# Third stacks prepared during the mixture, and the mixture's results copied out of PSUM by ScalarE and added to the residual late in group 2

## The chip, the cores and the metric

The kernel runs on one core of one Trainium2 chip. The metric is the device time of one execution in microseconds (us). Engines are named as in the profile: PE is TensorE (PEld its weight loads), DVE VectorE, ACT ScalarE, POOL GpSimd, SP SyncE; SPq and ACTq are the queues from which DMAs are issued.

## What is computed

One transformer layer on 1024 tokens of 256 channels: the input is normalised; a causal attention of 16 heads and a mixture of 8 experts (two per token) both read the normalised input; both results are added to the input.

```python
x = L0_attn_x
xn = _layernorm(x, axis=-1)
x = x + _L0_attn_ref(xn, ...) + _L0_ffn_ref(xn, ...)

# attention: 16 heads of 16 channels, causal
scores = jnp.einsum('bhqd,bhkd->bhqk', Qf, Kf) / jnp.sqrt(D)
probs = jax.nn.softmax(jnp.where(causal, scores, -jnp.inf), axis=-1)
out = jnp.einsum('bhqk,bhkd->bhqd', probs, V)

# mixture: every expert on every token, weighted by cw (zero but for the top two)
a = jax.nn.silu(g) * u
expert_out = jnp.einsum('tef,efd->ted', a, down_w)
y = jnp.einsum('ted,te->td', expert_out, cw) * SCALE
```

## The kernel before

The instructions of each engine stand in a fixed order, written out by hand; engines meet at semaphores. The program has three parts. A preparation normalises the input, projects it to queries, keys and values and splits fp32 numbers into a high and a low part. Then comes the **mixture**, 16 steps f = 0 to 15 (8 experts, two halves of the tokens each, list `MIXU`). Then come four **groups** of four heads of attention, g = 0 to 3, with 12 slots each (`ATTU`: a half of the queries and a tile of 128 keys). The residual lives in `xs`.

In a mixture step TensorE makes gate and up (L1041), ScalarE a tanh (L604), VectorE two products (L791, L798), GpSimd the product with the token weights `cwb` (L468, `act_t`), VectorE a cast to the high part (L805, `act_hi`), GpSimd the low part (L473, `act_lo`). Two steps later TensorE multiplies by the down weights (L1053); these sums stay in PSUM banks 2 to 5 (`MIXB`) over all steps. In even steps GpSimd also splits an expert's weights ahead of the product (L451, L452). `cwb` has three buffers; SP issues the broadcast for step f when step f-3 has been multiplied (`spread_weight`, L354).

For attention the queries and keys of a group are gathered by DMA into a **stack**, `qst[g % 3]` and `kst[g % 3]`, twelve loads from SP's queue (`load_stack`). A stack's query part must first hold zeros and its key part ones outside the loaded rows. The third stack, index 2, shares memory with buffers of the preparation and the mixture (`early` and `late`), so that GpSimd clears it only once the last down matmul is done (`late_free`, `clear_stack(2)`). SP then loads it. In group 1 GpSimd clears `qst[0]` again for group 3, and SP loads that.

The softmax's row maxima are found ahead: TensorE makes scores of the group after (L1019, `row_scores`) into banks 7, 0 and 1, and VectorE reduces them (L817, L822). In a group TensorE makes scores (L1091), ScalarE exponentiates them into `prob` (L622), GpSimd sets what lies above the diagonal to zero (L483, semaphore `kept`), and TensorE multiplies by the values (L1108) into bank 5. After each half ScalarE copies that bank (L611, `oraw`), and VectorE and GpSimd turn, weigh and turn it back (L887, L491 to L497, L924, `onrm`).

At the hand-over from mixture to attention VectorE adds the four banks of the mixture to `xs` (L868, semaphore `mix_done`). The first scores write banks 2, 3 and 4, and wait for that; the first values write bank 5 and wait for all four adds, four exponentials and two selects.

Of the kernel before, what the change touches and what calls it, by code (L numbers as in the profile page):

```python
# [23 lines left out]
P = 128  # L24
# [104 lines left out]

def thirds(items):
    items, n = list(items), len(items)
    return [items[n * k // 3:n * (k + 1) // 3] for k in range(3)]
# [44 lines left out]
def block_kernel(nc, x, small, w_qk, w_vr, w_pj, w_exp, out):  # L178
    with ExitStack() as ctx:
# [34 lines left out]
        with ExitStack() as early:  # L214
            def eb(name, shape, dt=F32):
                return sb(name, shape, dt, early)
            wqk_raw = eb("wqk_raw", [P, CC, 2 * C])
            wvr_raw = eb("wvr_raw", [P, CC, C + E])
            warm = eb("warm", [P, HALF], BF16)
            pj_raw = eb("pj_raw", [P, G, C])  # L220
            cwT = wqk_raw[0:E, :, :].rearrange("e k c -> e (k c)")
            wT = [eb(f"wT_{n}", [P, CC, 3 * C + E], F32R) for n in ("hi", "lo")]
            eraw = eb("eraw", [P, 4, 2 * C + C])
            egu = [[eb(f"gate_up_{n}{b}", [P, 2 * C], F32R) for n in ("hi", "lo")] for b in range(2)]
            edn = [[eb(f"down_{n}{b}", [P, C], F32R) for n in ("hi", "lo")] for b in range(3)]
            act_t = [eb(f"act_t{b}", [P, HALF]) for b in range(3)]
            act_s = [[eb(f"act_{n}{b}", [P, HALF], F32R) for n in ("hi", "lo")] for b in range(2)]
            cwb = [eb(f"cwb{b}", [P, HALF]) for b in range(3)]
        with ExitStack() as late:
            def lb(name, shape, dt=F32):  # L230
                return sb(name, shape, dt, late)
            qst.append(lb("q_stack2", [P, GH, T], F32R))
            kst.append(lb("k_stack2", [P, GH // 2, T], F32R))
            prob = [lb(f"prob{b}", [P, GH, HALF]) for b in range(3)]
            oraw = [lb(f"oraw{b}", [P, HALF]) for b in range(2)]
# [40 lines left out]
        act_w, act_hi, act_lo, down_mm = (sem(n) for n in ("act_w", "act_hi", "act_lo", "down_mm"))  # L276
        mix_done = sem("mix_done")
        max_mm, max_used, mx_done, negm_done = (sem(n) for n in ("max_mm", "max_used", "mx_done", "negm_done"))
# [25 lines left out]
        def _(sp):  # L304
# [27 lines left out]
            def load_stack(g, parts=range(3)):  # L332

                for i in parts:
                    for r in range(2):
                        load_q(g, i, r)
                        load_k(g, i, r)

            def load_row(g):

# [27 lines left out]
            for f in range(3, len(MIXU)):  # L368
# [5 lines left out]
                if f == 8:  # L374
                    load_experts(3)
            load_row(0)
            late_free(sp)
            sp.wait_ge(stack_set, 3)
            load_stack(2)
            for g in range(1, G):  # L380
                load_row(g)
                if g + 2 < G:
                    sp.wait_ge(stack_set, 3 + g)
                    load_stack(g + 2)
# [8 lines left out]
        def _(pool):  # L393
            def ones_stack(b):

                pool.memset(kst[b][:, :, :].bitcast(F32), 1.0).then_inc(stack_set, 1)

            def clear_stack(b):

                pool.memset(qst[b][:, :, :].bitcast(F32), 0.0)  # L400
                pool.memset(kst[b][:, :, :].bitcast(F32), 1.0).then_inc(stack_set, 1)
# [61 lines left out]
            for f, (e, hf) in enumerate(MIXU):  # L463
# [6 lines left out]
                if f == len(MIXU) - 1:  # L470
                    break
                pool.wait_ge(act_hi, f + 1)
                pool.tensor_tensor(act_s[f % 2][1][:, :], act_t[f % 3][:, :], act_s[f % 2][0][:, :],  # L473
                                   ALU.subtract).then_inc(act_lo, 1)
            late_free(pool)
            clear_stack(2)

# [22 lines left out]
            def place_output(m):  # L500
# [3 lines left out]
                if m == 4:  # L504
                    pool.wait_ge(stack_in[3], 16 * STACK_DMAS)
                pool.tensor_copy(o_s[g][:, hf * HALF:(hf + 1) * HALF], onrm[m % 2][:, :]).then_inc(o_done, 1)

            for n in range(G * NATT):
                if n == NATT:
                    pool.wait_ge(st_mm, entries_before(NATT))  # L510
                    pool.wait_ge(stack_set, 3)
                    pool.memset(qst[0][:, :, :].bitcast(F32), 0.0).then_inc(stack_set, 1)
                    pool.wait_ge(stack_set, 4)
                if on_diagonal(n):
# [17 lines left out]
        def _(act):  # L532
# [72 lines left out]
            def evacuate(n):  # L605
# [5 lines left out]
                nc.scalar.activation(oraw[m % 2][:, :], PVB[:, :], ACT.Copy).then_inc(o_out, 1)  # L611

            late_free(act)
            for g in range(G):
# [16 lines left out]
        def _(dve):  # L631
# [214 lines left out]
            for f in range(len(MIXU)):  # L846
# [15 lines left out]
                if turns(-1, f):  # L862
                    join_max(0)
            dve.wait_ge(res_in, 16)
            for b in range(4):
                dve.wait_ge(down_mm, len(MIXU) - 1 + b // 2)
                r = xs[:, 2 * b:2 * b + 2, :].rearrange("p t c -> p (t c)")
                nc.vector.tensor_tensor(r, r, MIXB[b][:, :], ALU.add).then_inc(mix_done, 1)  # L868

# [68 lines left out]
            for g in range(G):  # L938
                for i in range(NATT):
# [11 lines left out]
                    if turns(g, i):  # L951
                        join_max(g + 1)
            add_out(0)
            add_out(1)
# [5 lines left out]
        def _(pe):  # L960

            def keep_warm(n):

                for _ in range(n):
                    nc.tensor.matmul(bank[7][:, :], warm[:, 0:P], warm[:, :], start=True, stop=True)

# [43 lines left out]
            def row_scores(g, i):  # L1010

                qt, k0, wc, w, piece, heads = MAXU[i]
                if i == 0:
                    pe.wait_ge(stack_in[g], 16 * STACK_DMAS)
                before = MAX_BANK[g * NMAX + i][1]
# [183 lines left out]
```

## Time and profile before

| | us |
|---|---|
| median of 3 runs (255.04 to 256.8) | 255.84 |
| the profiled execution's own time | 258.25 |
| its span, first to last instruction | 256.4 |
| PE busy | 238.0 (93%) |
| DVE busy | 174.9 (68%) |
| POOL busy | 125.9 (49%) |
| ACT busy | 115.9 (45%) |

Matmuls are pipelined, so a slice in which PE is busy throughout need not be full. The busy share is a mean over parts with different limits. What follows is read from the stretch around 116 to 147 us, where the mixture ends and group 0 begins, and from the mixture between 50 and 100 us.

### The profile page before, as it was taken

The numbers are of one execution on the slowest core, as the hardware profiler recorded it, in microseconds if no ns is written. First come the engines' busy times: TensorE is split into PE (matmuls) and PEld (weight loads), VectorE is DVE, ScalarE is ACT, GpSimd is POOL, SyncE is SP. The second block draws the span as 40 slices with busy tenths as digits, with TensorE's granted clock in tenths as the row PEclk, the third lists the DMA queues.
The fourth block names the chain that finished last, engine by engine and source line by source line (L and its number), as shares of the span: only waits on it lengthen the run. The fifth ranks groups of instructions, "written<-read, shape, count | busy, mean of one in ns | idle before, by whom it ended". The sixth has DMA issues, their size and how long they took to land.

```text
span 256.4 us, 4016 instructions
## 1 busy us (share of the span) xinstructions
PE 238.0 (93%) x1359; PEld 158.2 (62%) x1359; DVE 174.9 (68%) x515; ACT 115.9 (45%) x235; POOL 125.9 (49%) x171
## 2 busy tenths in 40 slices
PE   8769999899999999999879999999999999999981
PEld 2349876688788888787536545555555453566541
DVE  2995765477777677885938998899988992116043
ACT  2147854220220302000326657676575678785830
POOL 8268962947585575744651623556104460263100
PEclk9989999999999999999958999999999999999999
DMA  6922049977931103100069100591000000001102
GB/s 200 403 75 106 0 79 227 255 144 125 175 154 42 57 27 82 45 1 3 1 98 133 17 4 1 82 144 26 5 3 0 0 0 9 0 0 51 33 4 83
DMA packets 6982, 18.55 MB, mean 72 GB/s; under 512 B 1704, under 2 KB 2216, under 8 KB 6064
## 3 DMA queue, kind: packets, MB, share of 16 engines
q1 hardware_dynamic: 6368, 17.57, 30.4%
q10 hardware_dynamic: 592, 0.71, 0.8%
q8 instruction: 11, 0.18, 0.3%
q14 instruction: 11, 0.09, 0.1%
HBM read 10.77 MB, written 1.08 MB: 46 GB/s over the span
## 4 chain that ended last, share of the span: by engine, by line
PE 54%; DVE 19%; POOL 7%; DMA 5%; ACT 5%; issue 4%; SPq 4%; DVEq 0%; ACTq 0%
PE banks L1108 12%; PE banks L1091 10%; PE banks L1041 10%; PE banks L1019 10%; DVE banks L822 6%; PE banks L1053 5%; DVE mx L817 4%; PE banks L1127 3%; DMA k_stack<-kT_hi 3%; DMA xs<-in_x 2%; ACT prob L622 2%; PE banks L1001 2%; SPq L323 2%; ACT act_t L604 1%; POOL q_stack L457 1%
## 5 line engine op out<-in xcount | busy, mean ns | idle before, releaser
L622 ACT ACTIVATE prob<-banks 128x512 f32<-128x512 f32 (+2 forms) x160 | 77.4, 558 | 43.9 <-PE banks L1091 43.6
L1019 PE MATMUL banks<-k_stack,q_stack 128*128 128x512 f32 (+3 forms) x192 | 63.2, 363 | 2.8 <-DMA k_stack<-kT_hi 1.0
L822 DVE CUSTOM_DVE_ANT_0 banks<-banks,mask_w 128x128 f32<-128x128 f32 (+3 forms) x128 | 59.5, 511 | 2.9 <-PE banks L1019 2.4
L1091 PE MATMUL banks<-q_stack,k_stack 128*128 128x512 f32 (+2 forms) x160 | 59.7, 411 | 0.2 <-DVE xs L868 0.2
L483 POOL TENSOR_SCALAR_AFFINE_SELECT prob<-prob 128x256 f32<-128x256 f32 x64 | 25.2, 406 | 56.5 <-ACT prob L622 55.9
L1091 PEld LDWEIGHTS banks<-q_stack,k_stack 128*128 128x128 f32 x160 | 29.1, 191 | 33.0 <-ACT prob L622 22.3
L817 DVE TENSOR_REDUCE mx<-banks 128x1 f32<-128x512 f32 x64 | 41.7, 683 | 7.2 <-PE banks L1019 7.0
L1108 PE MATMUL banks<-prob,v_aug 128*32 128x512 f32 (+3 forms) x384 | 42.0, 510 | 2.7 <-issue 1.8
L1019 PEld LDWEIGHTS banks<-k_stack,q_stack 128*128 128x128 f32 x192 | 35.4, 193 | 13.6 <-DVE mx L822 5.1
L473 POOL TENSOR_TENSOR act_lo<-act_t,act_hi 128x512 fp32r<-128x512 f32 x15 | 19.3, 1288 | 27.5 <-DVE act_hi L805 27.5
L604 ACT ACTIVATE act_t<-banks 128x512 f32<-128x512 f32 x16 | 9.6, 598 | 46.1 <-PE banks L1041 46.0
L1041 PE MATMUL banks<-xnT_hi,gate_up_hi 128*128 128x512 f32 x64 | 25.6, 401 | 0.3
L1041 PE MATMUL banks<-xnT_hi,gate_up_lo 128*128 128x512 f32 x64 | 25.2, 394 | 0.0
L1041 PE MATMUL banks<-xnT_lo,gate_up_hi 128*128 128x512 f32 x64 | 25.2, 394 | 0.0
L791 DVE SCALAR_TENSOR_TENSOR act_t<-act_t,banks 128x512 f32<-128x512 f32 x16 | 11.0, 687 | 19.3 <-ACT act_t L604 19.3
L468 POOL TENSOR_TENSOR act_t<-act_t,cwb 128x512 f32<-128x512 f32 x16 | 20.7, 1292 | 5.9 <-DMA cwb<-cw_scratch 5.9
L1053 PE MATMUL banks<-down_hi,act_hi 128*128 128x256 f32 x64 | 18.3, 285 | 0.7 <-POOL act_lo L473 0.4
L1053 PE MATMUL banks<-down_lo,act_hi 128*128 128x256 f32 x64 | 18.1, 283 | 0.0
L1053 PE MATMUL banks<-down_hi,act_lo 128*128 128x256 f32 x64 | 18.1, 282 | 0.0
L822 DVE DVE_READ_ACCUMULATOR2_ANT mx<- 128x1 f32 x128 | 17.8, 139 | 0.0
L1108 PEld LDWEIGHTS banks<-prob,v_aug 128*32 128x32 f32 x384 | 7.8, 109 | 15.5 <-issue 7.2
L887 DVE STREAM_TRANSPOSE oturn<-oraw 128x512 f32<-128x512 f32 x7 | 5.0, 712 | 13.6 <-ACT oraw L611 13.6
(152 smaller groups left out, 342.7 us busy)
## 6 DMA issues: line engine op xcount, KB each, us to landing
cwb<-cw_scratch SPq DMA_DIRECT2D x16, 256.0 KB, 3.6
eraw<-in_w_exp SPq DMA_DIRECT2D x4, 768.0 KB, 8.1
q_stack<-qT_hi SPq DMA_DIRECT2D x16, 128.0 KB, 4.5
k_stack<-kT_hi SPq DMA_DIRECT2D x16, 128.0 KB, 5.2
xs<-in_x SPq DMA_DIRECT2D x1, 1024.0 KB, 4.6
q_stack<-qT_lo SPq DMA_DIRECT2D x8, 128.0 KB, 5.2
k_stack<-kT_lo SPq DMA_DIRECT2D x8, 128.0 KB, 5.4
xs<-in_x SPq DMA_DIRECT2D x3, 256.0 KB, 4.9
```

The source lines that it names most:

```text
L468: pool.tensor_tensor(act_t[f % 3][:, :], act_t[f % 3][:, :], cwb[f % 3][:, :], ALU.mult).then_inc(act_w, 1)
L473: pool.tensor_tensor(act_s[f % 2][1][:, :], act_t[f % 3][:, :], act_s[f % 2][0][:, :], ALU.subtract).then_inc(act_lo, 1)
L483: pool.affine_select(out=part, in_=part, compare_op=ALU.is_ge, fill=0.0, base=0, pattern=[[0, 2], [1, P]], channel_multiplier=-1).then_inc ...
L604: nc.scalar.activation(act_t[f % 3][:, :], GATEB[:, :], ACT.Tanh, scale=0.5).then_inc(th_done, 1)
L622: nc.scalar.activation(prob[n % 3][:, heads[0]:heads[-1] + 1, 0:w], STB[s % 4][:, 0:len(heads) * w].rearrange("p (h q) -> p h q", h=len(he ...
L817: ins = nc.vector.tensor_reduce(mx[g % 2][:, piece, slot(heads[0]), qt:qt + 1], max_bank(g, i)[:, 0:w], AX, ALU.max)
L822: ins = nc.vector.tensor_tensor_reduce(src, src, mask_w[:, HALF - w:HALF], 1.0, MASKED, ALU.add, ALU.max, mx[g % 2][:, piece, slot(hh), qt ...
L1019: ins = nc.tensor.matmul(max_bank(g, i)[:, j * wc:(j + 1) * wc], qst[g % 3][:, slot(hh), qt * P:(qt + 1) * P], kst[g % 3][:, hh // 2, k0:k ...
L1041: ins = nc.tensor.matmul(b[:, :], egu[e % 2][a][:, at + c * P:at + (c + 1) * P], xnT[z][:, c, hf * HALF:(hf + 1) * HALF], start=(c == 0 an ...
L1053: ins = nc.tensor.matmul(MIXB[tt // 2][:, (tt % 2) * C:(tt % 2 + 1) * C], act_s[f % 2][a][:, t * P:(t + 1) * P], edn[e % 3][z][:, :], star ...
L1091: nc.tensor.matmul(STB[s % 4][:, 0:len(heads) * w].rearrange("p (h q) -> p h q", h=len(heads)), kst[g % 3][:, heads[0] // 2, kt * P:(kt + ...
L1108: ins = nc.tensor.matmul(PVB[hh * PAD:(hh + 1) * PAD, q0 - hf * HALF:HALF], vaug[:, kt, g * GH + hh, :], prob[n % 3][:, hh, 0:w], start=(k ...
```

## The change

GpSimd clears `qst[2]` in four quarters behind mixture steps 3 to 6 and fills `kst[2]` behind step 7. To make room the tile `warm` is widened, so that these two stacks now lie over buffers that are read for the last time in the preparation or in steps 2 and 3. SP waits for this in front of its broadcast for step 9 and issues the twelve loads of stack 2 behind the broadcasts for steps 9, 10 and 11. For group 3 GpSimd's second clearing of `qst[0]` is gone: two DMAs copy rows of zeros over the rows that held the maxima (`clear_rows`), and SP issues them and the twelve loads when all score matmuls of group 0 have been issued.

ScalarE copies the four mixture banks into a new tile `mixed` and signals `mix_done`; VectorE adds `mixed` to `xs` in the last two slots of group 2.

```diff
-            warm = eb("warm", [P, HALF], BF16)
+            warm = eb("warm", [P, HALF + 416], BF16)
...
+            mixed = lb("mixed", [P, 4, HALF])
...
+            def clear_rows(g):
+                for r in range(2):
+                    at, clear = r * HEADROWS + STK, (1 - r) * HEADROWS + STK
+                    sp.dma_start(qst[g % 3][at:at + 2, 2 * r:2 * r + 2, :].bitcast(F32),
+                                 qst[g % 3][clear:clear + 2, 2 * r:2 * r + 2, :].bitcast(F32)).then_inc(stack_in[g], 16)
...
                 if f == 8:
                     load_experts(3)
+                    sp.wait_ge(stack_set, 3)
+                if 9 <= f < 12:
+                    load_stack(2, [f - 9])
             load_row(0)
-            late_free(sp)
-            sp.wait_ge(stack_set, 3)
-            load_stack(2)
             for g in range(1, G):
                 load_row(g)
                 if g + 2 < G:
-                    sp.wait_ge(stack_set, 3 + g)
+                    sp.wait_ge(st_mm, entries_before(g * NATT))
+                    clear_rows(g + 2)
                     load_stack(g + 2)
...
+                if f == 3:
+                    pool.wait_ge(prep_mm, len(PREP))
+                    pool.wait_ge(pj_lo, 2)
+                    pool.wait_ge(cw_out, 16)
+                if 3 <= f < 7:
+                    pool.memset(qst[2][:, f - 3, :].bitcast(F32), 0.0)
+                if f == 7:
+                    ones_stack(2)
             late_free(pool)
-            clear_stack(2)
...
-                if n == NATT:
-                    pool.wait_ge(st_mm, entries_before(NATT))
-                    pool.wait_ge(stack_set, 3)
-                    pool.memset(qst[0][:, :, :].bitcast(F32), 0.0).then_inc(stack_set, 1)
-                    pool.wait_ge(stack_set, 4)
...
+            act.wait_ge(ew_lo, E)
+            for b in range(4):
+                act.wait_ge(down_mm, len(MIXU) - 1 + b // 2)
+                nc.scalar.activation(mixed[:, b, :], MIXB[b][:, :], ACT.Copy).then_inc(mix_done, 1)
             late_free(act)
...
-            dve.wait_ge(res_in, 16)
-            for b in range(4):
-                dve.wait_ge(down_mm, len(MIXU) - 1 + b // 2)
+            def add_mixture(b):
                 r = xs[:, 2 * b:2 * b + 2, :].rearrange("p t c -> p (t c)")
-                nc.vector.tensor_tensor(r, r, MIXB[b][:, :], ALU.add).then_inc(mix_done, 1)
+                dve.wait_ge(mix_done, len(MIXB))
+                dve.wait_ge(res_in, 16)
+                nc.vector.tensor_tensor(r, r, mixed[:, b, :], ALU.add).then_inc(mix_added, 1)
...
+                    if g == G - 2 and i >= NATT - 2:
+                        for b in (2 * (i - NATT + 2), 2 * (i - NATT + 2) + 1):
+                            add_mixture(b)
+            dve.wait_ge(mix_added, 4)
             add_out(0)
```

The order of GpSimd's instructions in the mixture, from the low part of step 3 (`act_lo`) to that of step 4, before:

```order
L473 TENSOR_TENSOR act_lo<-act_t,act_hi 128x512 [waits act_hi]
L451 TENSOR_TENSOR gate_up_lo<-eraw,gate_up_hi 128x512 [waits ew_hi]
L452 TENSOR_TENSOR down_lo<-eraw,down_hi 128x256
L468 TENSOR_TENSOR act_t<-act_t,cwb 128x512 [waits up_used,cwb_in1]
L473 TENSOR_TENSOR act_lo<-act_t,act_hi 128x512 [waits act_hi]
```

and the same place now:

```order
L482 TENSOR_TENSOR act_lo<-act_t,act_hi 128x512 [waits act_hi]
L489 MEMSET q_stack 128x1024 [waits cw_out,pj_lo,prep_mm]
L460 TENSOR_TENSOR gate_up_lo<-eraw,gate_up_hi 128x512 [waits ew_hi]
L461 TENSOR_TENSOR down_lo<-eraw,down_hi 128x256
L477 TENSOR_TENSOR act_t<-act_t,cwb 128x512 [waits up_used,cwb_in1]
L482 TENSOR_TENSOR act_lo<-act_t,act_hi 128x512 [waits act_hi]
```

A quarter of the clear now stands between the low part of step 3 and the weight split and product of step 4.

GpSimd at the end of the mixture, from the product of step 15 (the last of `act_t`) into the causal selects of group 0, before:

```order
L468 TENSOR_TENSOR act_t<-act_t,cwb 128x512 [waits up_used,cwb_in0]
L400 MEMSET q_stack 128x4096 [waits down_mm]
L401 MEMSET k_stack 128x2048
L483 AFFINE_SELECT prob<-prob 128x2x128 [waits p_done] x12
L491 TENSOR_TENSOR oturn<-oturn,osum 128x16x16 [waits o_step]
```

and now:

```order
L477 TENSOR_TENSOR act_t<-act_t,cwb 128x512 [waits up_used,cwb_in0]
L499 AFFINE_SELECT prob<-prob 128x2x128 [waits p_done,down_mm]
L499 AFFINE_SELECT prob<-prob 128x2x128 [waits p_done] x11
L507 TENSOR_TENSOR oturn<-oturn,osum 128x16x16 [waits o_step]
```

The two memsets are gone from there; the selects wait only for exponentials (`p_done`) and the end of the mixture.

SP's queue from the experts' last load (`eraw`, issued in step 8) on, before:

```order
L311 DMA eraw<-in_w_exp 128x1536 [waits ew_lo]
L354 DMA cwb<-cw_scratch 128x512 [waits act_w] x7
L345 DMA q_stack<-negm 1x16x128 [waits max_used]
L345 DMA q_stack<-negm 1x16x128 x3
L323 DMA q_stack<-qT_hi 16x2048 [waits stack_set,down_mm]
L329 DMA k_stack<-kT_hi 16x2048
```

and now:

```order
L317 DMA eraw<-in_w_exp 128x1536 [waits ew_lo]
L367 DMA cwb<-cw_scratch 128x512 [waits act_w,stack_set]
L329 DMA q_stack<-qT_hi 16x2048
L335 DMA k_stack<-kT_hi 16x2048
L329 DMA q_stack<-qT_hi 16x2048
L335 DMA k_stack<-kT_hi 16x2048
L367 DMA cwb<-cw_scratch 128x512 [waits act_w]
```

The broadcast for step 9 now waits for `stack_set` too, and four stack loads stand between it and the broadcast for step 10; the same four stand behind each of the next two.

## Rows read from the trace of the kernel before

**Rows 1.** Page, second part: granted clock of TensorE in 40 slices, in tenths

```profile
PEclk9989999999999999999958999999999999999999
```

**Rows 2.** Busy time by stretches: us, each engine (instructions), granted clock, DMA share, GB/s

```profile
128.00:130.00 2.00, 0.21 (x2) 0.00 (x0) 1.09 (x6) 0.41 (x2) 2.00 (x4) 0.84 0.00 0
130.00:132.00 2.00, 1.96 (x9) 0.33 (x9) 0.00 (x0) 0.00 (x0) 0.66 (x2) 0.50 1.07 119
```

**Rows 3.** Timeline of PE: start, duration, instruction, [idle before it and its releaser]

```profile
9.78 1.64 PE L981 MATMUL banks<-identf,xs 128*128 128x128 f32 x8 [1.48 <-DVE xs L671]
...
15.09 1.73 PE L981 MATMUL banks<-identf,xs 128*128 128x128 f32 x8 [2.37 <-DVE xs L671]
...
130.04 1.93 PE L1108 MATMUL banks<-prob,v_aug 128*32 128x512 f32 x8 [1.83 <-issue]
```

**Rows 4.** Timeline of POOL, in the mixture and at its end

```profile
63.83 1.29 POOL L473 TENSOR_TENSOR act_lo<-act_t,act_hi 128x512 fp32r<-128x512 f32 x1 [0.89 <-DVE act_hi L805]
...
74.62 1.29 POOL L473 TENSOR_TENSOR act_lo<-act_t,act_hi 128x512 fp32r<-128x512 f32 x1 [0.81 <-DVE act_hi L805]
...
80.04 1.28 POOL L473 TENSOR_TENSOR act_lo<-act_t,act_hi 128x512 fp32r<-128x512 f32 x1 [2.88 <-DVE act_hi L805]
...
85.67 1.29 POOL L473 TENSOR_TENSOR act_lo<-act_t,act_hi 128x512 fp32r<-128x512 f32 x1 [1.15 <-DVE act_hi L805]
86.91 1.29 POOL L468 TENSOR_TENSOR act_t<-act_t,cwb 128x512 f32<-128x512 f32 x1
...
93.66 1.29 POOL L468 TENSOR_TENSOR act_t<-act_t,cwb 128x512 f32<-128x512 f32 x1
...
97.59 1.29 POOL L468 TENSOR_TENSOR act_t<-act_t,cwb 128x512 f32<-128x512 f32 x1
...
123.96 3.52 POOL L400 MEMSET q_stack<- 128x4096 f32 x1 [3.01 <-PE banks L1053]
127.41 1.80 POOL L401 MEMSET k_stack<- 128x2048 f32 x1
129.18 1.48 POOL L483 TENSOR_SCALAR_AFFINE_SELECT prob<-prob 128x256 f32<-128x256 f32 x4
```

**Rows 5.** Timeline of ACT: the first exponentials, and a copy of a PSUM bank

```profile
124.66 2.16 ACT L622 ACTIVATE prob<-banks 128x512 f32<-128x512 f32 x4 [7.98 <-PE banks L1091]
...
140.58 0.60 ACT L611 ACTIVATE oraw<-banks 128x512 f32<-128x512 f32 x1 [0.26 <-PE banks L1108]
```

**Rows 6.** Timeline of DVE: step 4's cast, the adds, the gap behind group 2

```profile
63.33 0.42 DVE L805 CAST act_hi<-act_t 128x512 fp32r<-128x512 f32 x1
...
123.27 2.47 DVE L868 TENSOR_TENSOR xs<-xs,banks 128x512 f32<-128x512 f32 x4
...
222.32 0.71 DVE L887 STREAM_TRANSPOSE oturn<-oraw 128x512 f32<-128x512 f32 x1 [8.92 <-ACT oraw L611]
```

**Rows 7.** The chain that ended last: start, duration, engine and line

```profile
65.07 0.50 PE banks L1019
...
146.38 0.71 DVE onrm L924
...
163.59 1.06 PE banks L1108 x8
...
177.66 0.71 DVE onrm L924
...
208.93 0.71 DVE onrm L924
```

**Rows 8.** Timeline of SP's queue: stack 1's loads between two broadcasts

```profile
52.22 0.83 SPq L323 DMA_DIRECT2D q_stack<-qT_hi  x1
...
55.54 0.59 SPq L354 DMA_DIRECT2D cwb<-cw_scratch  x1
```

**Rows 9.** The tile of the weights' broadcasts: who waited for it, and landing times

```profile
  DMA cwb<-cw_scratch: 5.9, 1
...
DMA to landing us min/median/max: 3.0/3.3/7.1
```

More of the change, by code:

```diff
@@ L128, in slot, with stack_dmas @@
     return hh % 2 * (GH // 2) + hh // 2
+def stack_dmas(g):
+    return STACK_DMAS + (2 if g >= 3 else 0)
 def thirds(items):
@@ L276, in block_kernel @@
         act_w, act_hi, act_lo, down_mm = (sem(n) for n in ("act_w", "act_hi", "act_lo", "down_mm"))
-        mix_done = sem("mix_done")
+        mix_done, mix_added = sem("mix_done"), sem("mix_added")
         max_mm, max_used, mx_done, negm_done = (sem(n) for n in ("max_mm", "max_used", "mx_done", "negm_done"))
@@ L394, in ones_stack @@
             def ones_stack(b):
-                pool.memset(kst[b][:, :, :].bitcast(F32), 1.0).then_inc(stack_set, 1)
-            def clear_stack(b):
-                pool.memset(qst[b][:, :, :].bitcast(F32), 0.0)
                 pool.memset(kst[b][:, :, :].bitcast(F32), 1.0).then_inc(stack_set, 1)
@@ L504, in place_output @@
                 if m == 4:
-                    pool.wait_ge(stack_in[3], 16 * STACK_DMAS)
+                    pool.wait_ge(stack_in[3], 16 * stack_dmas(3))
                 pool.tensor_copy(o_s[g][:, hf * HALF:(hf + 1) * HALF], onrm[m % 2][:, :]).then_inc(o_done, 1)
             for n in range(G * NATT):
-                if n == NATT:
-                    pool.wait_ge(st_mm, entries_before(NATT))
-                    pool.wait_ge(stack_set, 3)
-                    pool.memset(qst[0][:, :, :].bitcast(F32), 0.0).then_inc(stack_set, 1)
-                    pool.wait_ge(stack_set, 4)
                 if on_diagonal(n):
@@ L964, in keep_warm @@
                 for _ in range(n):
-                    nc.tensor.matmul(bank[7][:, :], warm[:, 0:P], warm[:, :], start=True, stop=True)
+                    nc.tensor.matmul(bank[7][:, :], warm[:, 0:P], warm[:, 0:HALF], start=True, stop=True)
             pe.wait_ge(warm_set, 1)
@@ L1013, in row_scores @@
                 if i == 0:
-                    pe.wait_ge(stack_in[g], 16 * STACK_DMAS)
+                    pe.wait_ge(stack_in[g], 16 * stack_dmas(g))
                 before = MAX_BANK[g * NMAX + i][1]
```

## The prediction

> **What bounds the kernel now.** I read the slices of the page first. The row of the granted TensorE clock [rows 1] stands at nine tenths or more almost everywhere; the reader is to see two dips, an 8 in the third slice (12.8 to 19.2 us) and a 5 and an 8 just after the middle of the span, from 128 us on. The busy time by stretches then shows the second dip closely [rows 2]: between 128 and 130 us TensorE works 0.21 of 2 us, from 130 the clock is 0.50, which is the lower level of 1.2 GHz; it comes back within the next slice. This is where the mixture hands over to attention group 0.
>
> The timelines of the engines there say why. TensorE has nothing to run from about 128.2 to 130.04 us, then starts the first value matmuls (L1108) after 1.83 us of idle [rows 3]. They wait for `kept`, that is for GpSimd's causal selects of the first probabilities. GpSimd began its clearing of the third stacks only when the mixture's last down matmul had ended, at 123.96, spent 3.52 and 1.80 us on it, and reached the selects at 129.18 [rows 4]. ScalarE's four exponentials had been done since 124.66 + 2.16 = 126.8 [rows 5]. VectorE in the meantime spent 2.47 us on adding the mixture to the residual [rows 6]; the maxima, whose banks TensorE needs, queued behind.
>
> The chain of waits gives the price. From the first values of a group to the turned-back output of its first half (`onrm`), group 0 takes 130.04 to 146.38, 16.34 us; group 1 takes 163.59 to 177.66, 14.07 us [rows 3, 7]. So group 0 loses 2.27 us behind the stall too, and the half clock lies exactly there. From `onrm` to `onrm` groups then keep a pitch of 31.28 and 31.27 us [rows 7].
>
> **The change, part by part.**
>
> *Clearing taken off the hand-over (term A).* With the two clears gone, GpSimd stands ready when the exponentials arrive, and ScalarE is late next. It now makes four copies of the PSUM banks first. One such copy takes 0.60 us by the copy of the values' bank (`oraw`), and 0.54 us in a row by the four exponentials of the same size [rows 5]; these are the two bounds. Banks 2 and 3 are complete with the last but one `down`, 2.4 us before the end, in a stretch where ScalarE has been idle for 7.98 us, so the first two copies are hidden. If that cover were gone they would cost 1.1 us. The last two follow the end of the mixture: 123.9 + 1.1 = 125.0. Four exponentials: + 2.16 = 127.2. The second of the two selects, 0.4 us: 127.6 us. TensorE's own work up to there ends earlier: its scores and row scores waited for VectorE's adds, which are gone, so it should reach the values near 127 us and wait some 0.8 us. The values start at 127.6 in place of 130.04: **2.4 us won**.
>
> A rule of the Trainium skill speaks against this part: "VectorE: DVE Perf Modes", section "Rules for kernel authors", advises to read a matmul's output straight from PSUM unless many operations follow the copy. Here one add follows each. By the rule the four copies, 2.2 us, are pure extra; with all four on the path instead of two, 1.1 us more, the forecast below would be 252.7. ScalarE's row bears the rule out for the last two copies only: the first two run where the engine has nothing to do.
>
> *The clock (term B).* If a wait of 0.8 us leaves the clock up, the stretch to `onrm` falls from 16.34 to at most the 14.07 us of group 1. It can fall below, since group 0 has no earlier half to turn: group 1 holds two VectorE transposes of 0.71 us there [rows 6, 7]. So B lies between 2.27 and 2.27 + 1.42 = 3.7 us. TensorE is nearly as full as VectorE in that stretch, so I take a value near the lower end: **2.7 us**.
>
> *Clearing put into the mixture (term C).* GpSimd gets four clears of a quarter, 0.88 us each by a fourth of the whole clear's 3.52, behind its steps 3 to 6, and the fill of `kst[2]`, 1.80 us, behind step 7 [rows 4]. What they push is the next step's multiplication, and behind it VectorE's cast (0.42 us) [rows 6]. GpSimd's idle time between the two, less the cast, is the slack. Steps with an expert split ahead have little: 0.89 − 0.42 = 0.47 us at step 4, 0.81 − 0.42 = 0.39 at step 6, 1.15 − 0.42 = 0.73 at step 8; the delays are 0.41, 0.49 and 1.07 us. Odd steps have far more (2.88 − 0.42 = 2.5 us at step 7) and hide theirs. Queued behind the late cast are VectorE's product with the up bank and one maximum, and the row scores of TensorE that wait for that maximum's bank: the chain goes this way at step 4 (it returns to TensorE at 65.07 us [rows 7]), while around steps 6 and 8 it lies on TensorE alone, which covers a part. Bounds: 0.4 us, the one on the chain, and 2.0, all three. I take **0.8 us lost**, the first and a part of the second.
>
> *Transfers and the rest.* The twelve loads of the third stacks move into steps 9 to 11 of SP's queue, behind a wait for the fill; their price, if not hidden, is the second rival below. The four adds move to VectorE's last slots of group 2, ahead of a gap of 8.92 us [rows 6]: free, and 2.5 us without that gap. The fourth stacks lose GpSimd's clear in group 1 and get two small row copies on SP's queue, ahead of its twelve loads. Only group 1 contains that clear, yet the pitches with it and without it agree to 0.01 us [rows 7]: worth nothing. The warm-up tile's larger memset stands ahead of the first input's arrival: nothing.
>
> *Sum.* 2.4 + 2.7 − 0.8 = 4.3 us. The profiled execution's own time is 258.25 us, its span 256.4; 258.25 − 4.3 = 253.95. The median of the runs, 255.84, is 0.9907 of that execution, so the forecast is **251.6 us**.
>
> **The rivals.**
>
> *The clock falls all the same.* The wait of 0.8 us in front of the values stays, and TensorE has holes of some tenths before it. Against it: a pause of 1.48 us at 9.78 did not bring the clock down in its slice, one of 2.37 us at 15.09 did, and 1.83 us with the holes did [rows 1, 3]. Then B is gone: 2.4 − 0.8 = 1.6 us, 254.3 us. The Trainium skill, "TensorE: Matmul & The Clock Gate", section "What's actually happening", says that the gate's phase does not begin with the kernel, so that the point where the clock changes differs between runs; by it this case could hold in one execution and not in the next. No row of one execution can show that.
>
> *The weights' broadcasts come late (slower than before).* SP now stands at the fill of `kst[2]`, until about 80.04 + 1.28 + 1.80 + 0.8 = 83.9 us, and only then issues the broadcast for step 9, which GpSimd needs at 86.91 + 2.0 = 88.9 (its row, plus C's 0.8 and the 1.07 of step 8, rounded up). A broadcast lands 3.3 us after its issue in the median, 7.1 at most [rows 9]: 87.2, or 91.0, 2.1 late. The next two are each behind four stack loads, which took 3.3 us to issue for the second stacks (52.22 to 55.54 [rows 8]) and somewhat more for the next four; say 4.0, with 0.6 for the broadcast's own issue. Broadcast 10 is issued at 88.5 and lands at 91.8 to 95.6, needed at 93.66 + 0.8 = 94.5; broadcast 11 at 93.1, lands at 96.4 to 100.2, needed at 97.59 + 0.8 = 98.4 [rows 4]. At the median all three are in time by 1.7 to 2.7 us; at the maximum they are late by 2.1, 1.1 and 1.8, together 5.0 us: 4.3 − 5.0 = −0.7, 256.5 us. It decides from 4.3 us of lateness on. For it: the slack is thin. Against it: the second stacks were loaded between such steps in the same way, and GpSimd's only wait for a broadcast is that for the first, of 5.9 us [rows 9].
>
> *The mixture costs all of C's bound and more*, with B at its lower end or partly lost: 1 to 2.5 us won, 253.3 to 254.8 us.
>
> **How the numbers follow.** The forecast with the clock up has 0.64; its own range is 2.4 + 3.7 − 0.4 = 5.7 won (250.2 us) to 2.4 + 2.3 − 2.0 = 2.7 won (253.2 us). The fallen clock has 0.22, the dear mixture 0.08, the late broadcasts 0.06. The range of 250.2 to 254.6 takes in the first and nearly all of the second. One per cent, 2.6 us, is about what a measurement of this kernel can tell from no change; it divides at 253.3. Faster: nearly all of the first case and some of the second, 0.67. Within one per cent: most of the second and third, 0.28. Slower: the worst of the last, 0.05.
>
> **What would show it.** Step A: the values of group 0 start about 3.7 us after the last `down`, in place of 6.1, and the selects wait for ScalarE, not for a memset. Step B: the granted clock stays near 1.00 across the hand-over, and `onrm` follows the values by 14 us or less. Step C: `down`'s last matmul ends about 0.8 us later than 123.9; GpSimd has no wait for `cwb` at steps 9 to 11. The forecast is wrong if the clock still shows 0.50 after the hand-over, if the mixture ends more than 2 us later, or if another wait (SP's queue, the row of group 1) takes up the 5 us behind group 0.

## The result, and the profile after

| | before | changed |
|---|---|---|
| median, same comparison | 255.87 us (254.91 to 256.8) | 253.66 us (252.79 to 254.43) |
| ratio | | 0.9893 [0.9859, 0.9928] |
| profiled execution, its span | 258.25 us, 256.4 | 253.56 us, 251.8 |

The change made the kernel faster by 2.2 us in the median. The forecast was 251.6 us, a gain of 4.3. By the medians the change is 0.9 per cent, on the near side of 253.3 us, where the prediction divides "within one per cent" (0.28) from "faster" (0.67); by the ratio it is just beyond one per cent. The ratios, here and below, leave out executions counted as slow, one of 313.85 us of the kernel with the clock held up and two of 258.48 and 258.60 us of the kernel before; this one is also not the quotient of its two medians, which is 0.9914.

The two profiled executions differ by more than the medians, 4.69 us, and that difference turns out to be the point of this case.

The granted clock in 40 slices of the changed kernel; the dip behind the middle that [rows 1] show is gone:

```profile
PEclk9979999999999999999999999999999999999997
```

The stretches of [rows 2], now:

```profile
128.00:130.00 2.00, 1.61 (x11) 0.71 (x12) 0.68 (x3) 0.45 (x3) 1.01 (x3) 1.00 0.00 0
130.00:132.00 2.00, 2.00 (x18) 1.39 (x17) 1.84 (x4) 1.36 (x3) 0.81 (x2) 1.00 0.00 0
```

The timeline of PE, its last down matmul and the first values ([rows 3] before):

```profile
124.45 0.28 PE L1073 MATMUL banks<-down_hi,act_lo 128*128 128x256 f32 x1
...
128.39 1.06 PE L1128 MATMUL banks<-prob,v_aug 128*32 128x512 f32 x8 [0.60 <-ACT prob L637]
```

The last down matmul of the kernel before, in the same view:

```profile
123.61 0.28 PE L1053 MATMUL banks<-down_hi,act_lo 128*128 128x256 f32 x1
```

The mixture ends at 124.45 + 0.28 = 124.73 and the values follow 3.66 us later; before it ended at 123.61 + 0.28 = 123.89 and they followed 130.04 − 123.89 = 6.15 us later. TensorE waits 0.60 us in place of 1.83. The timeline of ACT at the hand-over shows what is late now, and that of POOL that it waits for exponentials only:

```profile
122.39 1.09 ACT L627 ACTIVATE mixed<-banks 128x512 f32<-128x512 f32 x2 [4.87 <-PE banks L1073]
124.77 1.09 ACT L627 ACTIVATE mixed<-banks 128x512 f32<-128x512 f32 x2 [1.29 <-PE banks L1073]
125.74 2.63 ACT L637 ACTIVATE prob<-banks 128x512 f32<-128x512 f32 x6
```

```profile
126.97 0.41 POOL L499 TENSOR_SCALAR_AFFINE_SELECT prob<-prob 128x256 f32<-128x256 f32 x1 [5.18 <-ACT prob L637]
```

Two copies lie hidden, two on the path. From the values to `onrm`, in the timeline of DVE, and on to the next two groups:

```profile
142.03 0.71 DVE L940 STREAM_TRANSPOSE onrm<-ohl 128x512 f32<-128x512 f32 x1
...
173.31 0.71 DVE L940 STREAM_TRANSPOSE onrm<-ohl 128x512 f32<-128x512 f32 x1
...
204.60 0.71 DVE L940 STREAM_TRANSPOSE onrm<-ohl 128x512 f32<-128x512 f32 x1
...
209.01 2.48 DVE L884 TENSOR_TENSOR xs<-xs,mixed 128x512 f32<-128x512 f32 x4
...
218.00 0.71 DVE L903 STREAM_TRANSPOSE oturn<-oraw 128x512 f32<-128x512 f32 x1 [6.52 <-ACT oraw L622]
```

142.03 − 128.39 = 13.64 us in place of 16.34 [rows 7]; pitches of 31.28 and 31.29 us, as before. The late adds take 2.48 us out of the gap in front of `oturn`, which falls from 8.92 [rows 6] to 6.52: free.

The mixture paid. The casts of steps 3, 4, 6, 8, 9 and 15 in the timeline of DVE, first of the kernel before, then of the changed one:

```profile
57.95 0.42 DVE L805 CAST act_hi<-act_t 128x512 fp32r<-128x512 f32 x1
...
74.12 0.42 DVE L805 CAST act_hi<-act_t 128x512 fp32r<-128x512 f32 x1
...
85.17 0.42 DVE L805 CAST act_hi<-act_t 128x512 fp32r<-128x512 f32 x1
89.96 0.42 DVE L805 CAST act_hi<-act_t 128x512 fp32r<-128x512 f32 x1
...
120.98 0.43 DVE L805 CAST act_hi<-act_t 128x512 fp32r<-128x512 f32 x1 [1.38 <-POOL act_t L468]
```

```profile
57.60 0.42 DVE L820 CAST act_hi<-act_t 128x512 fp32r<-128x512 f32 x1
63.51 0.43 DVE L820 CAST act_hi<-act_t 128x512 fp32r<-128x512 f32 x1 [0.40 <-POOL act_t L477]
...
74.91 0.43 DVE L820 CAST act_hi<-act_t 128x512 fp32r<-128x512 f32 x1 [0.48 <-POOL act_t L477]
...
87.12 0.43 DVE L820 CAST act_hi<-act_t 128x512 fp32r<-128x512 f32 x1 [1.08 <-POOL act_t L477]
90.69 0.42 DVE L820 CAST act_hi<-act_t 128x512 fp32r<-128x512 f32 x1
...
121.83 0.43 DVE L820 CAST act_hi<-act_t 128x512 fp32r<-128x512 f32 x1 [1.38 <-POOL act_t L477]
```

Counted from step 3's cast, step 4 is 0.53 us later than before (63.51 − 57.60 = 5.91 against 63.33 − 57.95 = 5.38), step 6 1.14, step 8 2.30, step 9 1.08 and step 15 1.20 (64.23 against 63.03). So the pushes at steps 4, 6 and 8 add 0.53, 0.61 and 1.15 us, 2.3 together. What step 8 added is recovered at step 9, what steps 4 and 6 added stays, and 0.12 comes on later. Where that is from, the timeline of POOL shows, with a quarter of the clear, step 8's wait, the last clear and step 11's product, and the row of SP's queue behind it, with the landing times of the tile's view:

```profile
59.32 0.95 POOL L489 MEMSET q_stack<- 128x1024 f32 x1
...
80.85 1.29 POOL L482 TENSOR_TENSOR act_lo<-act_t,act_hi 128x512 fp32r<-128x512 f32 x1 [2.01 <-DVE act_hi L820]
82.08 1.81 POOL L410 MEMSET k_stack<- 128x2048 f32 x1
...
87.62 1.30 POOL L482 TENSOR_TENSOR act_lo<-act_t,act_hi 128x512 fp32r<-128x512 f32 x1 [0.54 <-DVE act_hi L820]
...
100.28 1.29 POOL L477 TENSOR_TENSOR act_t<-act_t,cwb 128x512 f32<-128x512 f32 x1 [1.93 <-DMA cwb<-cw_scratch]
```

```profile
91.38 0.58 SPq L367 DMA_DIRECT2D cwb<-cw_scratch  x1
...
DMA to landing us min/median/max: 3.3/5.0/8.8
```

At step 8 GpSimd's idle time of 1.15 us [rows 4] is down to 0.54, about the length of the cast: no slack is left. And GpSimd waits 1.93 us for the broadcast of step 11, issued at 91.38 behind eight stack loads and landed 8.8 us later.

### The profile page after: what moved, and what is told of

Its sections match the earlier page's. It is cut to its first block, busy times and chain, and to the rows that moved or that the text cites. A ratio compares the mean times of both kernels' runs of the same rounds, so it can differ in the third digit from the quotient of the medians.

```text
span 251.8 us, 4029 instructions
## 1 busy us (share of the span) xinstructions
PE 234.6 (93%) x1359; PEld 157.1 (62%) x1359; DVE 174.9 (69%) x515; ACT 117.4 (47%) x239; POOL 122.7 (49%) x173
## 3 DMA queue, kind: packets, MB, share of 16 engines
HBM read 10.77 MB, written 1.08 MB: 47 GB/s over the span
## 4 chain that ended last, share of the span: by engine, by line
PE 40%; DVE 18%; POOL 16%; DMA 7%; issue 7%; ACT 5%; SPq 5%; DVEq 0%; ACTq 0%; POOLq 0%
PE banks L1128 12%; PE banks L1111 10%; PE banks L1039 6%; DMA cwb<-cw_scratch 5%; DVE banks L837 5%; POOL act_t L477 4%; DVE mx L832 4%; PE banks L1061 3%; ACT prob L637 3%; PE banks L1147 3%; SPq L329 3%; POOL gate_up_lo L460 3%; PE banks L1021 2%; DMA xs<-in_x 2%; PE banks L1073 2%
## 5 line engine op out<-in xcount | busy, mean ns | idle before, releaser
L1111 PE MATMUL banks<-q_stack,k_stack 128*128 128x512 f32 (+2 forms) x160 | 58.5, 404 | 0.0
L1039 PEld LDWEIGHTS banks<-k_stack,q_stack 128*128 128x128 f32 x192 | 34.7, 188 | 14.1 <-DVE mx L837 6.8
L1128 PE MATMUL banks<-prob,v_aug 128*32 128x512 f32 (+3 forms) x384 | 40.9, 497 | 1.5 <-ACT prob L637 1.1
L1061 PEld LDWEIGHTS banks<-xnT_hi,gate_up_hi 128*128 128x128 f32 x64 | 12.1, 188 | 3.6 <-issue 1.0
```

What stands on the lines that cost most here:

```text
L1039: ins = nc.tensor.matmul(max_bank(g, i)[:, j * wc:(j + 1) * wc], qst[g % 3][:, slot(hh), qt * P:(qt + 1) * P], kst[g % 3][:, hh // 2, k0:k ...
L1061: ins = nc.tensor.matmul(b[:, :], egu[e % 2][a][:, at + c * P:at + (c + 1) * P], xnT[z][:, c, hf * HALF:(hf + 1) * HALF], start=(c == 0 an ...
L1111: nc.tensor.matmul(STB[s % 4][:, 0:len(heads) * w].rearrange("p (h q) -> p h q", h=len(heads)), kst[g % 3][:, heads[0] // 2, kt * P:(kt + ...
L1128: ins = nc.tensor.matmul(PVB[hh * PAD:(hh + 1) * PAD, q0 - hf * HALF:HALF], vaug[:, kt, g * GH + hh, :], prob[n % 3][:, hh, 0:w], start=(k ...
```

## The experiments

The first four share one set of executions of the kernel before (median 256.26 us, 31 of them), the next four a second (256.24, 11), the last four a third (257.10, 11). Where two changed versions are compared, they ran side by side.

**The kernel before, once more.** No edit.

> The kernel before once more, unchanged. Theory 1 (the clock's fall at the hand-over happens in only a part of the executions, and the profiled one was one of those): the profile may show the granted clock near 1.00 between 128 and 136 us, then the values of group 0 to its onrm take about 14 us and the span is about 254 us; the single executions spread over 2 us, in step with their mean clock. Theory 2 (it falls in every execution): 0.50 again from about 129 to 136 us, 16.3 us from values to onrm, span about 256.

Ratio 1.0002 [0.9971, 1.0033]. In the profiled execution TensorE waited just as long, and the clock fell, but came back sooner. The first values, two stretches and `onrm`:

```profile
130.02 1.93 PE L1108 MATMUL banks<-prob,v_aug 128*32 128x512 f32 x8 [1.83 <-issue]
```

```profile
130.00:132.00 2.00, 1.98 (x9) 0.50 1.07 119
132.00:134.00 2.00, 2.00 (x13) 0.73 0.84 143
```

```profile
145.02 0.71 DVE L924 STREAM_TRANSPOSE onrm<-ohl 128x512 f32<-128x512 f32 x1
```

15.00 us from values to `onrm`, not 16.34, and between the 14 and the 16.3 of the two theories: the stall is the same in both executions, its price isn't.

**The kernel before with the clock held up.** TensorE runs small matmuls of no use into the values' bank while it waits; everything else stays.

```diff
                 n = g * NATT + i
+                if n == 0:
+                    pe.wait_ge(mix_done, len(MIXB))
+                    cold = identf[:, :].bitcast(BF16)
+                    for _ in range(14):
+                        nc.tensor.matmul(PVB[:, 0:2 * P], cold[:, 0:P], cold[:, :], start=True, stop=True)
                 pe.wait_ge(p_done, entries_before(n + 1))
```

> The kernel before with 14 small matmuls into the values' bank while TensorE waits for the causal selects; nothing else changes, so the values still start about 6.1 us after the last down. It prices the clock alone. Both theories: the profile shows the clock near 1.00 at the hand-over and 14 us or less from values to onrm. Theory 1: the median falls by 0 to 1.3 us only (ratio 0.995 to 1.0). Theory 2: by 2.3 to 2.7 us (0.990).

Ratio 0.9966 [0.9941, 0.9991], 0.9 us (0.2 to 1.5). The timeline of PE:

```profile
128.20 1.70 PE L1103 MATMUL banks<-identf 128*128 128x256 bf16 x14
130.20 1.06 PE L1113 MATMUL banks<-prob,v_aug 128*32 128x512 f32 x8 [0.30 <-issue]
```

The values start where they did, the clock is 1.00 and `onrm` comes at 143.81, 13.61 us later, as in the changed kernel. So this is term B alone, and over many executions it is worth 0.9 us, as the first theory had it.

**The stacks' half alone.** The changed kernel, with VectorE adding the four banks at the hand-over as before.

```diff
-            act.wait_ge(ew_lo, E)
-            for b in range(4):
-                act.wait_ge(down_mm, len(MIXU) - 1 + b // 2)
-                nc.scalar.activation(mixed[:, b, :], MIXB[b][:, :], ACT.Copy).then_inc(mix_done, 1)
...
-                nc.vector.tensor_tensor(r, r, mixed[:, b, :], ALU.add).then_inc(mix_added, 1)
+                nc.vector.tensor_tensor(r, r, MIXB[b][:, :], ALU.add).then_inc(mix_done, 1)
```

> The stacks' half of the change alone: third stacks prepared in the mixture, fourth stacks' rows cleared by DMA; VectorE adds the mixture at the hand-over as before. ScalarE's exponentials are then 0.4 us earlier than in the whole change, but VectorE's adds hold the row scores: TensorE reaches the values some 5 us after the last down in place of 3.7 (changed) and 6.1 (before). Theory 1: 1 to 1.5 us faster than before (0.994 to 0.996). If the late adds carry nothing: 2.2 us (0.991).

Ratio 0.9914 [0.9877, 0.9951], 254.26 us: nearly the whole gain, and the ratio that the expectation gave for late adds that carry nothing. The times can't tell whether the copies add to it; the traces can. In this one the values start 128.84 − 124.60 = 4.24 us after the last down, with no idle time of TensorE ahead of them:

```profile
127.70 0.44 PE L1030 MATMUL banks<-k_stack,q_stack 128*128 128x128 f32 x2 [0.16 <-DVE mx L828]
...
128.84 1.07 PE L1119 MATMUL banks<-prob,v_aug 128*32 128x512 f32 x8
```

Without the copies TensorE's own work is late, held up by VectorE's adds. The copies shorten the hand-over by 4.24 − 3.66 = 0.58 us on top, in the traces: all six profiled executions with four copies and without the clears there show 3.66.

**The copies' half alone.** The kernel before with ScalarE's copies and the late adds; GpSimd still clears the third stacks behind the mixture.

```diff
+                nc.scalar.activation(mixed[:, b, :], MIXB[b][:, :], ACT.Copy).then_inc(mix_done, 1)
...
-                nc.vector.tensor_tensor(r, r, MIXB[b][:, :], ALU.add).then_inc(mix_done, 1)
+                nc.vector.tensor_tensor(r, r, mixed[:, b, :], ALU.add).then_inc(mix_added, 1)
```

> The other half alone: ScalarE copies, VectorE adds late, GpSimd still clears the third stacks at the hand-over. The values wait for the selects behind the clears and start 6.1 us after the last down, as before; the clock falls as often as before. Both theories: no change, 0.998 to 1.002. If VectorE's earlier maxima were what counts: 1 us faster or more.

Ratio 1.0007 [0.9972, 1.0042]: no gain that can be told. Timelines of PE and POOL:

```profile
129.93 1.94 PE L1118 MATMUL banks<-prob,v_aug 128*32 128x512 f32 x8 [3.09 <-issue]
```

```profile
127.30 1.81 POOL L402 MEMSET k_stack<- 128x2048 f32 x1
129.06 1.13 POOL L484 TENSOR_SCALAR_AFFINE_SELECT prob<-prob 128x256 f32<-128x256 f32 x3
```

The values start where they did: TensorE is done sooner and waits 3.09 us instead of 1.83. The clock fell here too (0.50 between 130 and 132 us), and `onrm` came at 145.81, 15.88 us after the values. The copies only pay once the clears are gone; the two halves don't add up.

**The changed kernel, once more.** No edit.

> The changed kernel, untouched, profiled and timed once more. My theory: the granted clock stays near 1.00 across the hand-over in this execution too, and onrm of group 0 follows the first values by 13.6 us (13.64 in the first profile of the changed kernel), while kernels with the wait of before showed 15.0, 15.88 and 16.34 us. Median about 0.990 of the kernel before. Rival (that the clock fell in some executions whatever the kernel, and the first profile was a lucky one): a clock of 0.5 to 0.8 after the hand-over, 15 us or more to onrm.

253.11 us, ratio 0.9863 [0.9818, 0.9907]. The clock stayed at 1.00, and `onrm` followed the values by 141.56 − 127.97 = 13.59 us.

**Loads two steps later.**

```diff
+                if f == 11:
                     sp.wait_ge(stack_set, 3)
-                if 9 <= f < 12:
-                    load_stack(2, [f - 9])
+                if 11 <= f < 14:
+                    load_stack(2, [f - 11])
```

> The changed kernel with one edit: SP's wait for the fill and the twelve loads of the third stacks stand two steps later (steps 11 to 13 in place of 9 to 11). If GpSimd's wait of 1.93 us for the broadcast of step 11 costs time: that wait goes and the time falls by 0.3 to 0.8 us, near 253.1. If the clears' push alone is what the mixture lost (no slack at even steps): the last down ends where it did, 124.4 to 124.8 us, and the time stays at 253.7 within 0.4.

253.13 us against 253.11 of the changed kernel beside it: nothing. The wait for the broadcast is gone in its trace, and the last down ends at 124.71, as late as in the changed kernel (124.73); from step 3's cast to step 15's there are 121.81 − 57.72 = 64.09 us, against 63.03 before. So 1.9 us waited for a broadcast cost nothing that the median shows; the pushes are what the mixture lost. (The expectation's 253.1 was reckoned from an earlier comparison's 253.66, and fits only by that.)

**Clears at other steps.** Only odd steps are pushed, where GpSimd's idle time ahead of the low part was 2.3 to 3.0 us.

```diff
-                if 3 <= f < 7:
-                    pool.memset(qst[2][:, f - 3, :].bitcast(F32), 0.0)
-                if f == 7:
-                    ones_stack(2)
+                if f in (4, 6):
+                    for k in (f - 4, f - 3):
+                        pool.memset(qst[2][:, k, :].bitcast(F32), 0.0)
+                if f == 8:
+                    pool.memset(kst[2][:, 0, :].bitcast(F32), 1.0)
+                if f == 10:
+                    pool.memset(kst[2][:, 1, :].bitcast(F32), 1.0).then_inc(stack_set, 1)
```

SP's wait and the loads stand at steps 12 to 14.

> The changed kernel with the clears and fills regrouped: two quarters of qst[2] behind step 4, two behind step 6, one half of kst[2] behind step 8 and one behind step 10, so that only odd steps, which had 2 to 3 us of idle time on GpSimd, are pushed; the loads stand at steps 12 to 14. Theory that term C (0.8 to 1.3 us) is real and lies at even steps: last down back at 123.4 to 123.9 us, time 0.8 to 1.3 us below the changed kernel, 252.4 to 252.9, 0.985 of the kernel before. Rival (pushes at even steps are hidden by TensorE, and the later end of the mixture has another cause): within 0.3 us of the changed kernel.

252.56 us, ratio 0.9842 [0.9801, 0.9883], the best version here together with the one that adds two banks on VectorE, below: 0.55 us below the changed kernel beside it. The timeline of POOL behind step 4, and that of PE:

```profile
64.92 1.85 POOL L491 MEMSET q_stack<- 128x1024 f32 x2
...
69.19 1.29 POOL L483 TENSOR_TENSOR act_lo<-act_t,act_hi 128x512 fp32r<-128x512 f32 x1 [1.17 <-DVE act_hi L824]
```

```profile
123.38 0.28 PE L1077 MATMUL banks<-down_hi,act_lo 128*128 128x256 f32 x1
...
127.32 1.06 PE L1132 MATMUL banks<-prob,v_aug 128*32 128x512 f32 x8 [0.59 <-ACT prob L641]
```

Behind two quarters GpSimd still idles 1.17 us, of which the cast is 0.42: slack is left. From step 3's cast (57.82) to step 15's (120.76) there are 62.94 us, against 63.03 before and 64.23 in the changed kernel: the whole 1.2 us is back in the trace, half of it in the medians, whose ranges (251.81 to 253.37, 252.36 to 253.81) overlap. The later loads that are part of this edit gave nothing by themselves in the experiment above.

**The fourth stacks as before.** GpSimd clears `qst[0]` in group 1, in place of the row copies; SP waits for it.

```diff
-                    sp.wait_ge(st_mm, entries_before(g * NATT))
-                    clear_rows(g + 2)
+                    sp.wait_ge(stack_set, 3 + g)
...
+                    pool.memset(qst[0][:, :, :].bitcast(F32), 0.0).then_inc(stack_set, 1)
```

> The changed kernel with the fourth stacks cleared by GpSimd in group 1, as before, in place of the two row copies on SP's queue. The prediction put that part of the change at nothing: within 0.3 us of the changed kernel, with onrm pitches of 31.3 us in all groups. If the clear in group 1 had cost time: the pitch from group 0 to group 1 or from 1 to 2 is longer by up to 3.5 us, and the time is up by the same.

253.99 us, 0.9 above the changed kernel: the number misses. The trace of the profiled execution puts most of it elsewhere. The clear of 3.52 us lies in an idle stretch, and `onrm` keeps its pitch (142.84, 174.14, 205.41). The time is lost in the mixture, at step 11:

```profile
154.59 3.52 POOL L527 MEMSET q_stack<- 128x4096 f32 x1 [8.52 <-PE banks L1115]
```

```profile
101.09 1.29 POOL L476 TENSOR_TENSOR act_t<-act_t,cwb 128x512 f32<-128x512 f32 x1 [2.59 <-DMA cwb<-cw_scratch]
```

Here the broadcast came later, and the step from the cast of 96.71 to that of 102.42 takes 5.71 us in place of 4.92 before; with 1.93 waited it took 5.04, with 1.84 (the changed kernel once more) 4.96, with 1.44 (the stacks' half) 4.89. Up to about 1.9 us of lateness is covered there in these traces; of the 0.66 us more, 0.67 was paid. No line of this edit touches step 11, so the broadcast's lateness is one of this execution; whether the other five share it is not shown.

**The same with loads two steps later.** The edits of the two experiments together, so that no broadcast can be late.

```diff
-                if 9 <= f < 12:
-                    load_stack(2, [f - 9])
+                if 11 <= f < 14:
+                    load_stack(2, [f - 11])
...
+                    pool.memset(qst[0][:, :, :].bitcast(F32), 0.0).then_inc(stack_set, 1)
```

> The changed kernel with the fourth stacks cleared by GpSimd in group 1 as before, and with the third stacks' loads at steps 11 to 13, so that no broadcast can come late. If the 0.9 us that the same edit cost without this was the broadcast of step 11 (2.59 us waited in that profile): 0.988 or less of the kernel before, the same as the changed kernel with later loads (253.1). If the clear in group 1 has a price of its own that the pitch of onrm doesn't show: 0.5 us or more above that, 253.6 to 254.1.

253.52 us, ratio 0.9874 [0.9838, 0.991], with pitches of 31.30 and 31.30 us. By the ratio the excess is gone, by the time half of it is; the medians don't settle it. The trace of this execution shows no price of the clear.

**The last two banks added by VectorE.** The version with the clears regrouped; ScalarE copies the two early banks only.

```diff
-            for b in range(4):
-                act.wait_ge(down_mm, len(MIXU) - 1 + b // 2)
+            for b in range(2):
+                act.wait_ge(down_mm, len(MIXU) - 1)
...
+            for b in (2, 3):
+                dve.wait_ge(down_mm, len(MIXU))
+                r = xs[:, 2 * b:2 * b + 2, :].rearrange("p t c -> p (t c)")
+                nc.vector.tensor_tensor(r, r, MIXB[b][:, :], ALU.add).then_inc(mix_done, 1)
```

> The version with regrouped clears, and of the four copies out of PSUM only the two that come early left to ScalarE; VectorE adds the last two banks to the residual at the hand-over, straight from PSUM, 0.62 us each. If ScalarE's two late copies are what is late at the hand-over (3.66 us from the last down to the values, 1.09 us of it in the copies): ScalarE begins its exponentials by up to 0.5 us earlier, the values start 3.0 to 3.3 us after the last down, time 0.3 to 0.6 us below the regrouped version (0.982 of the kernel before). If the maxima queued behind VectorE's adds, or the scores that wait for the fourth bank, are late instead: 3.6 to 4.2 us and no gain, up to 0.5 us lost.

252.66 us, ratio 0.9840 [0.9801, 0.9879]: no different from the version that it starts from (0.9842). Timelines of ACT and PE:

```profile
124.24 2.17 ACT L641 ACTIVATE prob<-banks 128x512 f32<-128x512 f32 x4 [1.57 <-PE banks L1120]
```

```profile
125.99 0.44 PE L1048 MATMUL banks<-k_stack,q_stack 128*128 128x128 f32 x2 [0.23 <-DVE mx L836]
...
127.73 1.07 PE L1137 MATMUL banks<-prob,v_aug 128*32 128x512 f32 x8
```

ScalarE does begin 0.7 us sooner after the last down (124.24 − 123.91 = 0.33 us, against 124.68 − 123.66 = 1.02), but TensorE now waits for maxima that are behind the adds and reaches the values 3.82 us after the mixture, not 3.66. With four copies ScalarE is last at this hand-over, with two it is TensorE behind VectorE's adds, and the two ways differ by 0.16 us.

**Two more executions of the kernel before.** No edit.

> The kernel before, untouched, one more profiled execution. Three executions with its hand-over have been seen so far: the clock fell in each, and stood low for about 6.8 us (16.34 us from the first values to onrm), 3.4 us (15.00) and 6 us (15.88, with the copies). Theory that the length of the low stretch differs from execution to execution: values to onrm somewhere between 13.6 and 16.4 us, and the span shorter where it is shorter, at the same place of the first values (130.0 within 0.3 us). Rival (always the same fall; the spans differ elsewhere): 16.3 us again.

> As the run before it: the kernel before once more, another execution. Theory: values to onrm between 13.6 and 16.4 us, the span longer or shorter by the same amount as this stretch (255.1 with 15.00 us, 256.4 with 16.34). Rival: 16.3 us in every execution, spans that differ by what happens elsewhere.

They differ by 3.4 us. First the shorter execution, 254.83 us, then the longer, 258.20: the values, a stretch, `onrm`.

```profile
129.44 1.06 PE L1108 MATMUL banks<-prob,v_aug 128*32 128x512 f32 x8 [1.85 <-issue]
```

```profile
130.00:132.00 2.00, 2.00 (x21) 1.00 0.82 90
```

```profile
143.03 0.71 DVE L924 STREAM_TRANSPOSE onrm<-ohl 128x512 f32<-128x512 f32 x1
```

```profile
129.96 1.93 PE L1108 MATMUL banks<-prob,v_aug 128*32 128x512 f32 x8 [1.81 <-issue]
```

```profile
130.00:132.00 2.00, 2.00 (x9) 0.50 1.07 119
```

```profile
146.32 0.71 DVE L924 STREAM_TRANSPOSE onrm<-ohl 128x512 f32<-128x512 f32 x1
```

The waits are alike, 1.85 and 1.81 us. In one execution the clock did not fall at all, 13.59 us to `onrm`; in the other it fell as in [rows 2], 16.36. The first value matmuls show it directly, 1.06 us against 1.93.

## Why the prediction was right or wrong

**Step A, right.** 2.4 us were forecast; 6.15 − 3.66 = 2.5 came, by the steps named: two copies hidden, two on the path, then exponentials and selects. The wait of TensorE was 0.60 us where 0.8 was forecast. The rule cited from the Trainium skill ("VectorE: DVE Perf Modes", section "Rules for kernel authors") would have the copies pure loss; here the measurement decides the other way, 0.58 us of the hand-over gained by them in the traces, though the medians don't resolve it. But the copies' half alone shows that this holds only behind the removed clears.

**Step B, the one that failed.** The mechanism was right: the wait is short enough, the clock stays up, and against an execution in which it fell wholly the gain is 16.34 − 13.64 = 2.70 us, the value taken. Wrong was the step from this to the median: "The median of the runs, 255.84, is 0.9907 of that execution, so the forecast is 251.6". It spreads the 2.4 us by which the profiled execution lay above the median over the whole span. They lay in B itself. The four profiled executions of the kernel before took 13.59, 15.00, 16.34 and 16.36 us here, after waits of 1.81 to 1.85 us; without this stretch their spans are alike, 239.5 to 240.1 us. The one on which the sum rested was of the dearest kind. Of the 53 other executions of the kernel before that were timed beside the experiments, 14 had spans of 255.8 to 256.9 us, like that one (256.4), and all of these a mean clock of 0.977 to 0.979; the others lay at 252.7 to 255.4, and four of them had such a clock too. That the 14 fell wholly at the hand-over is inferred from these two numbers, as they have no trace. So the median holds only a part of the fall, and the change can win back only that: 0.9 us with the clock alone held up. The sum on the median is 2.5 + 0.9 − 1.2 = 2.2 us, 255.87 − 2.2 = 253.67; measured 253.66. That it fits so closely is luck: the 0.9 is known only to 0.2 to 1.5 us, and the second comparison gave 3.1 us, which the interval of the first (0.9859 to 0.9928, 1.8 to 3.6 us) holds too. On the profiled execution itself the forecast's 253.95 stands against 253.56; of that gain 0.35 us came ahead of step 3 (its cast at 57.60, not 57.95), in no term of the sum.

The range held the result by luck as well. In the traces the clock stayed up at the hand-over, and for that case the prediction's own range was 250.2 to 253.2 us, which 253.66 lies outside of. The whole range reached to 254.6 because it took in a fallen clock, which no trace of the changed kernel shows.

The page "TensorE: Matmul & The Clock Gate" of the Trainium skill, section "What's actually happening", states that the point where the clock changes differs between runs. The four executions agree with it (0 to 2.8 us for like waits). The prediction used it as a doubt about the changed kernel. It bore on the kernel before: the execution from which B was priced was itself one draw.

**Step C, right in mechanism, mis-sized within its bounds.** The delays of the even steps were 0.53, 0.61 and 1.15 us, forecast 0.41, 0.49 and 1.07; a part of the excess is that a quarter clear takes 0.95 us, not the 0.88 of a fourth of the whole. 1.2 us were lost where 0.8 was taken (bounds 0.4 and 2.0): step 6's delay was paid whole like step 4's and not in part, and only step 8's was covered. The regrouped clears take the loss away in the trace. The last down did end 0.84 us later, as the sign for this step said, but by luck: 1.20 lost, less the 0.35 by which this execution was early.

**The rivals.** The clock did not fall at the hand-over in any profiled execution of a version with the clears gone. The broadcasts came late in part, against the sign that GpSimd would have no wait for `cwb` at steps 9 to 11. Number 11 was forecast to land at 96.4 to 100.2 us and landed at 91.38 + 8.83 = 100.2, where two errors cancel: it was issued at 91.38 and not 93.1, and took 8.8 us where 7.1 was the most allowed for. But the 1.93 us waited cost 0.12, since step 11's lateness is covered up to about that much. Priced as fully paid, the rival was too dear. The row copies and the late adds cost nothing that a trace shows.

## What to carry to other kernels

If a term of the sum is a cost that one execution shows, such as a fallen clock, look whether that execution is above the median by about that amount; then the excess belongs to the term, and scaling the sum by median over profile counts it twice. Work moved off a hand-over into a loop should go behind the steps whose successor has slack, in pieces no larger than that slack. Two halves of a change that empty the same wait are priced together: whichever engine is last decides, and here one half alone gave nothing.

## What was not expected of the hardware

After the same idle time of TensorE, 1.81 to 1.85 us, the granted clock in the next stretch was 1.00 in one execution and 0.50 in three, for stretches of different length; it fell behind a wait of 3.09 us too, and waits of 0.30 and 0.60 us never brought it down in the profiles here. A broadcast that took 3.3 us to land in the median before ([rows 9], 7.1 at most) took 8.8 when it was queued behind eight loads of 128 KB, and 9.5 in another execution.
